# The seam between two layers: the second layer's weights, tile clears and semaphores are handled inside the first layer's last batch

## The diff under test

Tiles `w2`, `s_sb` and one tile for `kT` and `qT` now outlive the first layer, and the second layer's `kT`, `v` and scales lie in them. The weights' loads are issued once the last expert block's first product is done, and the last expert block is stored from ScalarE's queue. In the last batch's second half TensorE adds the causal mask to the scores by small bf16 products, and GpSimd masks nothing there. GpSimd clears the second layer's tiles, SyncE fills `shift` by DMA, loads the scales and raises the second layer's semaphores, all in the last batch. VectorE does the whole subtraction of 128 (GpSimd did `w_gate`) before the first rows are summed, and sums them tile by tile, each behind its own four gathers. The softmax of the gates comes a little earlier, the last experts' ticks are closer together, and the last store of `s` is waited for in the second layer.

```diff
-        m["kT"] = sb("kT", [P, 2, 4, T], F32R)
+        m["kT_qT"] = sb("kT_qT", [P, 2, 8, T], F32R)
         m["v"] = sb("v", [P, QT, G0, 32])
         m["large"] = sb("large", [P, KC * E * 2 * I])
+        m["w2"] = sb("w2", [P, KC, E * D])
+        m["s_sb"] = sb("s_sb", [P, QT, D])
         m["ring"] = ctx.enter_context(nc.psum_tensor("ring", [P, 4 * 512], F32))
         m["bank"] = [m["ring"][:, i * 512:(i + 1) * 512] for i in range(4)]
         m["bank"] += [ctx.enter_context(nc.psum_tensor(f"bank{i}", [P, 512], F32)) for i in range(4, 8)]
-        layer0(nc, a, m, t_rows, y_rows, s_rows)
-        layer1(nc, a, m, y_rows, s_rows, out)
+        s1 = sems(nc, ctx, LAYER1_SEMS + LAYER1_COUNTS)
+        s1["s_stored"] = ctx.enter_context(nc.semaphore("s_stored"))
+        layer0(nc, a, m, t_rows, y_rows, s_rows, s1)
+        layer1(nc, a, m, y_rows, s_rows, out, s1)
...
+def layer1_tiles(m):
+
+    parts, at, spare = {}, 0, m["w2"][:].rearrange("p k n -> p (k n)")
+    for name, columns in (("v", QT * H1 * 32), ("s_gate", HC), ("s_up", HC), ("s_both", HC), ("s_down", D)):
+        parts[name] = spare[:, at:at + columns]
+        at += columns
+    assert at <= spare.shape[1]
+    parts["kT"] = m["kT_qT"][:].rearrange("p c j t -> p j c t")
+    parts["v"] = parts["v"].rearrange("p (i h d) -> p i h d", i=QT, d=32)
+    return parts
+
+
+LAYER1_SEMS = ["tiles_cleared", "scales_in", "shift_whole", "scales", "rows_in1"]
...
-    LAST_AT = {**{t: n for t, n in EXPERTS_AT.items() if t <= 39}, 41: 2, 43: 1, 45: 1, 59: 1, 61: 1, 63: 1}
+    LAST_AT = {**{t: n for t, n in EXPERTS_AT.items() if t <= 29}, 31: 1, 33: 2, 34: 1, 36: 1, 38: 1, 40: 1,
+               41: 1, 57: 1, 60: 1, 63: 1, 66: 1}
...
+        kT, v = m["kT_qT"][:, 0].rearrange("p (h g) t -> p h g t", h=2), m["v"]
+        qT = m["kT_qT"][:, 1]
         sums = sb("sums", [P, NT])
         nmax = sb("nmax", [P, QT, H0])
-        nmaxT = sb("nmaxT", [H0, 3 * P], F32R)
+        beyond = sb("nmaxT", [P, 3 * P], F32R)
+        nmaxT = beyond[0:H0, :]
...
+                    if last:
+                        sp.wait_ge(s["key_scores"], 1 + KEY_PAIRS * B)
+                        sp.wait_ge(s["beyond_set"], 2)
+                        for w in range(1, 4):
+                            sp.dma_start(m["shift"][32 * w:32 * w + 1].rearrange("p n j t -> p (n j) t").bitcast(F32),
+                                         beyond[32 * w:32 * w + 1, :].bitcast(F32).unsqueeze(1).broadcast_to([1, 8, 3 * P])
+                                         ).then_inc(s1["shift_whole"], 16)
+                    for _ in range(TAIL_TICKS - 1):
...
+                def load_layer1():
+                    sp.wait_ge(s["hidden"], 1 + BLOCKS)
+                    columns = "(c p) n -> p c n"
+                    for dst, src in ((coming["raw_gate"], a["w_gate"].rearrange(columns, p=P)),
+                                     (coming["raw_up"], a["w_up"].rearrange(columns, p=P)),
+                                     (coming["raw_down"][:, 0:full, :], a["w_down"][0:full * P, :].rearrange(columns, p=P)),
+                                     (coming["raw_down"][0:ROWS[-1], full, :], a["w_down"][full * P:, :]),
+                                     (coming["w_qkv"], a["wqkv1"].rearrange(columns, p=P)),
+                                     (coming["w_o"], a["wo1"].rearrange(columns, p=P))):
+                        sp.dma_start(dst, src).then_inc(s["layer1_weights"], 16)
+                    sp.wait_ge(s["s_stored"], 1 + 16 * (B - 1))
+                    sp.dma_start(coming["s0"][:], s_rows.rearrange("(n p) d -> p n d", p=P)[:, 0:QT, :]
+                                 ).then_inc(s["first_s"], 16)
+
                 def experts():
                     for k in range(blocks + 1 if blocks else 0):
                         if k < blocks:
                             yield
                         if k >= 1:
+                            if last and k == blocks - 1:
+                                load_layer1()
                             yield
                         if k < blocks:
                             yield
                         if k >= 1:
-                            sp.wait_ge(s["y_made"], 1 + first + k)
-                            sp.dma_start(y_rows[bass.ds((first + k - 1) * P, P), :], y).then_inc(s["y_stored"], 16)
-                            yield
-                    if blocks == BLOCKS - (B - 2) * BPB:
-                        sp.wait_ge(s["y_stored"], 1 + 16 * BLOCKS)
-                        coming, full = layer1_data(m), HID // P
-                        sp.dma_start(coming["s0"][:], s_rows.rearrange("(n p) d -> p n d", p=P)[:, 0:QT, :]
-                                     ).then_inc(s["first_s"], 16)
-                        columns = "(c p) n -> p c n"
-                        for dst, src in ((coming["raw_gate"], a["w_gate"].rearrange(columns, p=P)),
-                                         (coming["raw_up"], a["w_up"].rearrange(columns, p=P)),
-                                         (coming["raw_down"][:, 0:full, :], a["w_down"][0:full * P, :].rearrange(columns, p=P)),
-                                         (coming["raw_down"][0:ROWS[-1], full, :], a["w_down"][full * P:, :]),
-                                         (coming["w_qkv"], a["wqkv1"].rearrange(columns, p=P)),
-                                         (coming["w_o"], a["wo1"].rearrange(columns, p=P))):
-                            sp.dma_start(dst, src).then_inc(s["layer1_weights"], 16)
+                            if not last or k < blocks - 1:
+                                sp.wait_ge(s["y_made"], 1 + first + k)
+                                sp.dma_start(y_rows[bass.ds((first + k - 1) * P, P), :], y).then_inc(s["y_stored"], 16)
+                            yield
+                    if last:
+                        sp.wait_ge(s["y_psum"], 1 + BLOCKS)
+                        for name in ("s_gate", "s_up"):
+                            sp.dma_start(tiles1[name][:, 0:full], a[name]).then_inc(s1["scales_in"], 16)
+                            sp.dma_start(tiles1[name][0:ROWS[-1], full:], a[name + "_rest"]).then_inc(s1["scales_in"], 16)
+                        sp.dma_start(tiles1["s_down"], a["s_down"].partition_broadcast(P)).then_inc(s1["scales_in"], 16)
+                        for name in LAYER1_COUNTS:
+                            sp.sem_inc(s1[name], 1)
+                        for name, n in (("f_made", QT), ("f_tanh", QT), ("x_made", QT), ("xn_made1", QT),
+                                        ("head_steps", HEAD_STEPS), ("s_in", 16)):
+                            sp.sem_inc(s1[name], n)
                         yield
 
                 if blocks:
...
-            sp.wait_ge(s["s_stored"], 1 + 16 * (B + 1))
+            sp.wait_ge(s1["shift_whole"], 16 * 3)
...
-                        if u >= 1:
+                        if u >= 1 and not (last and q >= HALF):
...
+                        pool.wait_ge(s["y_psum"], 1 + BLOCKS)
+                        pool.memset(tiles1["v"], 0.0).then_inc(s1["tiles_cleared"], 1)
+                        pool.wait_ge(s1["tiles_cleared"], 1)
+                        pool.memset(tiles1["v"][:, :, :, HD1:HD1 + 1], 1.0).then_inc(s1["tiles_cleared"], 1)
+                        pool.wait_ge(s["key_scores"], 1 + KEY_PAIRS * B)
+                        pool.wait_ge(s1["tiles_cleared"], 2)
+                        pool.memset(tiles1["kT"][64:P, :, 0, :].bitcast(F32), 0.0).then_inc(s1["tiles_cleared"], 1)
+                        pool.wait_ge(s1["tiles_cleared"], 3)
+                        pool.memset(tiles1["kT"][0:64, :, 1, :].bitcast(F32), 0.0)
+                        yield
                 if blocks:
                     weave(attention(), experts(), EXPERTS_AT if blocks == BPB else LAST_AT)
                 else:
                     weave(starting(head(), attention()), routing(), ROUTE_AT)
 
             batches(pool, batch)
-            pool.wait_ge(s["layer1_in"], 16 * QT * TOPK)
-            pool.wait_ge(s["layer1_weights"], 16 * 6)
-
-            nc.gpsimd.tensor_scalar(coming["w_gate"], coming["raw_gate"], -128.0, None, ALU.add)
...
-                        pe.wait_ge(s["masked"], 1 + KEY_PAIRS * b + HALF * h + HALF)
+                        pe.wait_ge(s["probs" if last and h == 1 else "masked"], 1 + KEY_PAIRS * b + HALF * h + HALF)
...
+                            masks = last and h == 1
+                            ins = pe.matmul(o[:], m["ones_at"][r, :], moving, start=False, stop=not masks)
+                            if masks:
+                                o = o[:].rearrange("p (j q) -> p j q", j=2 if u < 2 else 4)[:, :, 0:P]
+                                ins = pe.matmul(o, m["row_mask"][:], m["ident_bf"][:].unsqueeze(1).broadcast_to(
+                                    [P, o.shape[1], P]), start=False, stop=True)
...
+            for r in (slice(32, 64), slice(64, P)):
```

(134 more changed lines are left out.)

14 lines of the change are left out of this document (2 added, 12 removed).

## What the kernel has to compute

```python
x = L0_attn_x                       # 8 x 256 tokens, 256 columns
xn = layernorm(x)
s = attn0(xn)                       # 32 heads of 8 columns, 8 key groups, rotary, causal
g = silu(xn + moe0(xn))             # RMS norm, top 4 of 16 experts, hidden width 256
x = x + s * g
xn = layernorm(x)
s = attn1(xn)                       # 16 heads of 16 columns, causal
g = silu(down(silu(gate(xn)) * up(xn)))   # hidden width 704, int weights: (W - 128) * scale
x = x + s * g                       # the output
```

## The kernel as it stood

| what | value |
|---|---|
| profiled execution, its own time | 1126.49 us |
| its span | 1124.8 us |
| TensorE busy over the span | 968.5 us (86%) |
| TensorE busy, 684.00 to 692.00 us | 4.54 of 8.00 us, granted clock 0.50, 361 GB/s moved |
| TensorE busy, 692.00 to 699.00 us | 2.92 of 7.00 us, granted clock 0.50, 109 GB/s |
| TensorE busy, 699.00 to 719.50 us | 8.05 of 20.50 us, granted clock 0.58 |
| TensorE busy, 720.00 to 725.00 us | 0.00 of 5.00 us, granted clock 0.50 |
| TensorE busy, 733.00 to 743.00 us | 10.00 of 10.00 us, granted clock 1.00 |

### One profiled run, no edit

One profiled execution on the slowest core, in us unless ns is written; L12 is line 12 of the kernel. 1 busy time (PEld: TensorE's weight loads), 2 busy tenths in 40 slices (PEclk: granted clock), 3 DMA queues, 4 the chain that ended last, 5 costly groups with the idle time before them and its releaser, 6 DMA issues. The chain is left out here.

```text
span 1124.8 us, 18443 instructions
## 1 busy us (share of the span) xinstructions
PE 968.5 (86%) x5164; PEld 606.6 (54%) x5204; DVE 669.1 (59%) x1674; ACT 428.9 (38%) x854; POOL 315.3 (28%) x559
## 2 busy tenths in 40 slices
PE   1976798898898898898898895399999999999997
PEld 0842454554554554554554552276776667677665
DVE  7486472572662572572662665376867667686772
ACT  2325235335334334335334333134443343443333
POOL 4014225125234225125234216412212211222000
PEclk9675899999999998999999996599999999999999
DMA  8621011111111110111111115101101110110000
GB/s 282 242 83 70 28 48 31 47 48 37 40 46 34 40 48 28 47 48 37 39 46 37 44 35 169 54 25 43 34 28 34 33 29 29 42 34 28 20 10 11
DMA packets 36750, 59.32 MB, mean 53 GB/s; under 512 B 7073, under 2 KB 30689, under 8 KB 36209
## 3 DMA queue, kind: packets, MB, share of 16 engines
q1 hardware_dynamic: 28224, 26.59, 7.2%
q0 software_dynamic: 6864, 18.75, 6.3%
q10 hardware_dynamic: 1632, 13.63, 3.1%
HBM read 41.45 MB, written 16.91 MB: 52 GB/s over the span
## 5 line engine op out<-in xcount | busy, mean ns | idle before, releaser
L745 PE MATMUL bank<-large,expert_work 128*128 x316 | 152.0, 604 | 6.0 <-issue 4.4
L1246 DVE TENSOR_SCALAR expert_work<-bank 128x256 f32<-128x256 f32 x79 | 33.6, 425 | 169.4 <-PE bank L745 169.4
L1201 DVE TENSOR_REDUCE nmax<-ring 128x2 f32<-128x512 f32 (+1 forms) x192 | 119.8, 683 | 2.0 <-PE ring L639 1.2
L869 ACT ACTIVATE shared<-ring 128x1024 f32<-128x1024 f32 x96 | 95.4, 1025 | 49.5 <-PE ring L697 31.6
L905 ACT ACTIVATE expert_work<-expert_work 128x256 f32<-128x256 f32 x79 | 32.9, 417 | 171.3 <-DVE expert_work L1246 171.3
L1629 PE MATMUL bank<-xnT,large 128*128 128x256 f32 (+1 forms) x384 | 92.9, 381 | 0.0
L386 POOL DMA_INDIRECT rows_in<-normed_rows,rows_no x79 | 82.9, 1049 | 15.5 <-issue 8.7
L765 PE MATMUL bank<-w,expert_work 128*128 x316 | 87.1, 400 | 0.0
L382 POOL COPY rows_no<-block_tokens 128x1 uint32 (+1 forms) x79 | 15.6, 198 | 246.4 <-PE bank L576 233.5
L466 POOL TENSOR_SCALAR_AFFINE_SELECT shared<-shared 128x512 f32<-128x512 f32 (+1 forms) x96 | 82.3, 873 | 0.0
L745 PEld LDWEIGHTS bank<-large,expert_work 128*128 128x128 f32 x316 | 58.3, 193 | 44.4 <-issue 38.9
(11 more groups left out here) (265 smaller groups left out, 2059.4 us busy)
## 6 DMA issues: line engine op xcount, KB each, us to landing
expert_rows<-expert_work SPq DMA_DIRECT2D x79, 128.0 KB, 1.8
large<-in_w ACTq DMA_DIRECT2D x2, 4096.0 KB, 18.4
w<-in_w ACTq DMA_DIRECT2D x2, 2048.0 KB, 10.8
attention_rows<-s_sb SPq DMA_DIRECT2D x9, 256.0 KB, 2.1
large<-attention_rows SPq DMA_DIRECT2D x9, 256.0 KB, 3.4
normed_rows<-w SPq DMA_DIRECT2D x8, 256.0 KB, 18.0
out_x<-dout SPq DMA_DIRECT2D x8, 256.0 KB, 2.2
shift<-nmaxT SPq DMA_DIRECT2D x96, 6.0 KB
```

The lines of the kernel that those rows point to most:

```text
L745: ins = pe.matmul(HB[:], rowsT[:, c * P:(c + 1) * P], w1[:, c, bass.ds(e * 2 * I, 2 * I)], start=False, stop=(c == KC - 1))
L869: act.activation(dst, PAIR[slot].rearrange("p (g n) -> p g n", g=2), ACT.Exp, scale=float(HD0) ** -0.5).then_inc(s["probs"], 1)
L1201: V.tensor_reduce(dst, src, AX.X, ALU.max, negate=True).then_inc(s["row_max"], 1)
L1246: V.tensor_scalar(gate, HB[:, 0:I], LIMIT, 0.5, ALU.min, ALU.mult).then_inc(s["gate_in"], 1)
```

## Expected

The prediction took a chain of waits at the seam between the layers, no engine's work, to bound the kernel; 11 + 5.5 + 3 - 1.5 = 18 us off gave 1106 us, range 1099 to 1115.

## On the chip

The kernel now needs 0.6% less time.

The changed kernel took 1114.62 us (median of 20 runs, 1107.95 to 1123.84), the kernel before 1121.79 us (20 runs, 1116.05 to 1128.04). The ratio is 0.994, with a 95% interval from 0.9918 to 0.9962: faster by 7 us, where 18 were forecast.

A forecast was written before the change was run, and what follows sets the result against it.

The forecast's parts named there:

- The seam itself: Between the attention result's copy and TensorE's second-layer start: about 11 of 12.61 us go, roughly 1.5 remains.
- GpSimd's gathers ahead of its masks: Between last exponential and product of probabilities and values: GpSimd issues eight gathers before masking; about 5.5 of 6.47 us go.
- ScalarE's order behind the tanh: TensorE waits 4.27 us for a copy ScalarE holds behind the first rows' tanh; some 3 us go.
- VectorE's path: VectorE's sum of gathered rows, started at 695.32 before, should be ready near 704; may take back 1 to 2 us.
- The price of the masks on TensorE: Mask products cost TensorE perhaps 1 to 1.5 us at half clock, partly hidden behind exponentials; counted within the 5.5 us.
- The part ahead of the masks: Code before the last batch's second half: no term in the sum; the last exponential's end at 689.61 was the start point.
- Weights beside the stores: Strongest way to no gain: weights in flight delay last expert store and gathers, seam ends unchanged, about 1124 us; within 1%: 0.12.

## Afterwards

### Why the prediction was right in direction and wrong in size

The forecast was 18 us off 1124.34; 7 us came (1121.79 to 1114.62, ratio 0.994, interval 0.9918 to 0.9962). The stretch between the last batch's row-max transposes and the second layer's first transposes shrank from 61.99 to 56.28 us.

The main cause of the shortfall is that the last exponential of the first layer ended 40.45 us after those transposes instead of 25.59, 14.86 us later, where the forecast allowed about 1 us for the masks and nothing else. The largest single part that a run shows are the causal-mask products on TensorE: with them left out and all else of the change kept, the last exponential came 6.81 us earlier and the stretch was 5.07 us shorter. By the forecast's own terms:

- **The seam itself: right.** It said that about 11 of the 12.61 us between the attention result and the second layer would go, with 1.5 left. 10.71 us went, and 1.90 stayed.
- **GpSimd's gathers ahead of its masks: right about the wait.** It said that the wait of 6.47 us between the last exponential and the context product would go. It fell to 0.06 us.
- **ScalarE's order behind the tanh: right about the wait, with luck in the size.** It said 3 us less between the context product and the attention result. The wait for the copy fell from 4.27 to 1.16 us. The whole part fell from 17.32 to 13.87 us, 3.45 less, but the context product in it also ran 0.83 us faster, at a granted clock of 0.66 against 0.55; in the six kernels derived from the changed one the same part took 13.97 to 15.67 us.
- **VectorE's path: the amount came, the path was another.** It said that VectorE's sum of gathered rows would be ready near 704 and might take back 1 to 2 us. TensorE waited 2.28 us for VectorE ahead of its last context transposes instead of 0.77, 1.51 us more. But the sum began later and not earlier, 36.99 us after the transposes instead of 31.30: VectorE, in order, first waited 5.31 us for the transposes that TensorE held behind its masked scores.
- **The price of the masks on TensorE: wrong.** The step was "the mask products cost TensorE perhaps 1 to 1.5 us at its half clock, partly hidden behind the exponentials", a figure that rested on no row. The six exponentials of the second half took 8.92 us before and 16.48 after; with the mask products left out they took 8.39. So the mask products cost 8.1 us there, more than five times the estimate. Two things were overlooked. Ten of the twelve products lie in that time, at 0.39 to 0.61 us each but for one; they are 4.7 us by themselves, on an engine that then has no time to hide them: a pair took 0.86 us without them. And where they stood mattered: between two products on different groups of 32 rows they made these run one after the other. A pair took 2.52 us with each mask between, and 1.69 us with both masks behind; that order alone brought the six exponentials to 12.26 us. The Trainium skill says in "TensorEngine Tiling (Array Packing)", section "Tiling Modes", that changing the tiling mode drains TensorE, while tiles of one mode can run in parallel. The trace agrees as far as the overlap goes: 0.62 us for two products side by side, 0.62 and 0.79 us when split. The clock is part of this price: up to the end of the eleventh exponential the changed kernel took 12.68 us at a granted clock of 0.59, the same products took 8.91 in an execution at 1.00, and without masks it was 6.25 at 0.77.
- **The part ahead of the masks: put at nothing without a reason.** The forecast took the end of the last exponential in the old kernel as a fixed point. Ahead of the second half the exponentials already lagged by 5.40 us, and the context product by another 1.90, together 7.30. With the last experts' ticks put back as they were, the sixth exponential ended at 14.20 us instead of 17.65, so the closer ticks hold 3.45 us of the lag there (14.20 and 14.54 us in the two kernels with the old ticks, 16.58 to 20.02 in the five with the closer ones); the last expert result was copied out no earlier for them (14.97 us against 14.06 before). Of the 1.90 us, 1.74 are the context product itself: 4.53 us at a granted clock of 0.61, where before it took 2.79 at 1.00.
- **Weights beside the stores: seen as a rival, at nothing in the sum.** It named, as the way to no gain, that the loads delay the last stores. They did: two stores took 5.1 and 6.6 us to release their readers, and the last one before the change 2.5. The Trainium skill's "DMA: Bandwidth & Descriptors", section "Queues, rings and completion order", says that a DMA engine takes its queues in turn, a packet at a time; that fits a store that is slowed and not blocked, but no run here shows the turns. Loading the weights behind the last store removed the wait of the last copy, but VectorE then waited 4.15 us for the weights, with TensorE behind it, and the stretch was shorter by 1.17 us only, less than executions of the same code differ.

In numbers, against the sum of 11 + 5.5 + 3 - 1.5: the seam gave 10.71; the wait of 6.41 less the 7.56 by which the six exponentials grew gave -1.15 instead of 5.5; the part from the context product to the attention result gave 3.45 instead of 3 - 1.5 = 1.5; and the lag ahead gave -7.30 instead of 0. That is 5.71 us.

Why no single repair gave its own price back: the stretch is a braid of in-order queues. ScalarE holds exponentials behind expert copies, VectorE holds the context's normalisation behind the weights' subtraction, TensorE holds the last scores behind that. With the masks behind, the loads late and the ticks put back together, the stretch was 57.53 us, no shorter than the changed kernel's 56.28, as VectorE waited 8.42 us for weights and TensorE 5.52 us for VectorE. What is shown is that the masks on TensorE are the largest single part of the loss (6.81 of the 14.86 us by which the last exponential came later). With them left out it still came 8.05 us later than before the change, and how this splits between ticks, store waits and the time at which the clock fell is shown in parts only: the same code ended the sixth exponential at 17.65 us in one execution and at 20.02 in another.

### What to carry to other kernels

When work moves from an engine that is off the path to one that looks idle there, price it at the clock of that stretch and in the place where it will stand, and not as the engine's share of idle time. Keep products on different row groups next to each other, and put a full-height product behind the group and not inside it. When a wait is removed, check that what ended before it still ends there: here 20.57 us went behind the last exponential, and the last exponential itself moved by 14.86.

### What the runs showed of the hardware that was not expected

- At a granted clock of 0.50 (1.2 GHz) a key pair of four products on 32-row groups took 0.86 us, with two full-height bf16 products behind them 1.69 us, and with one behind each of the last two 2.52 us.
- The clock fell at different times in kernels with the same code up to there. In the changed kernel it was still 1.00 at 14 to 16 us of the stretch, with TensorE idle for the 2 us ahead of the fall. In the kernel with the masks behind both products and in the one without mask products it fell inside 10 to 12 us (granted 0.93 and 0.91 there, 0.50 after). With the experts' ticks put back it fell inside 5 to 10 us, where TensorE was busy for 4.34 of 5.00 us and granted 0.83; in the kernel before it had 4.33 us busy at the same place and kept 1.00. So how busy TensorE was just ahead doesn't tell these apart; what sets the fall off stays open.
- VectorE's subtraction of the mean for one tile took 0.40 us at 702.86 and 2.02 us at 705.26, the latter beside GpSimd's clear of half of `kT` that began at 705.33 and ended at 707.13. In all seven kernels with the change this subtraction ended 0.15 to 0.16 us behind the end of such a clear, whether it had begun just ahead of that clear (2.02 us long) or some 0.77 us behind its start (1.18 us long). In the changed kernel the sums of the gathered rows that followed took 2.04 us beside the second clear, as they took 2.05 with none. A kernel without the clears was not tried.
